# A fused attention and feed-forward layer: five x buffers at the front, weight tiles loaded two a slot, 16 early gate/up tiles

### What is the reference?

```python
def attn(x, Wq, Wk, Wv, Wfc):              # b, s, dm = 4, 8192, 1024
    h, hd = (16, 64)
    Q = (x @ Wq.T).reshape(b, s, h, hd)
    K = (x @ Wk.T).reshape(b, s, h, hd)
    V = (x @ Wv.T).reshape(b, s, h, hd)
    scores = jnp.einsum('bshd,bstd->bsht', Q, K) / math.sqrt(hd)
    attn = jax.nn.softmax(scores, axis=-1)
    out = jnp.einsum('bsht,bstd->bshd', attn, V).reshape(b, s, dm)
    return out @ Wfc.T

def ffn(x, w_gate, w_up, w_down):          # hidden 3072, int32 weights
    wg, wu = w_gate * (1 / 127.0), w_up * (1 / 127.0)
    wd = w_down * (1 / 127.0)
    gate = jnp.einsum('bsd,hd->bsh', x, wg)
    up = jnp.einsum('bsd,hd->bsh', x, wu)
    h = jax.nn.silu(gate) * up
    return jnp.einsum('bsh,dh->bsd', h, wd)

x = x + attn(layernorm(x), Wq, Wk, Wv, Wfc)
x = x + ffn(layernorm(x), w_gate, w_up, w_down)
```

### Which lines change?

- The first nine x tiles use five buffers, `xt[0:2]` and `xr[0:3]`, with a semaphore for each tile. Tiles 4 to 8 are issued one after the other after the second K weight half has landed, ahead of the V stores; the later tiles use `xt` with the parity swapped.
- On ScalarE `rstd(4)` and `rstd(5)` follow the eviction of product 15, and `rstd(6)` to `rstd(8)` the evictions of pairs of Q products.
- The first feed-forward input is loaded in slot (6, 1), the first 20 gate/up weight tiles two a slot in ten slots from (6, 4) to (7, 5), the second input in (7, 7). Before, (7, 0) and (7, 1) had all of them.
- 16 hidden tiles run within attention, from slot (7, 0) on, and not 14 from (7, 2) on; ScalarE does their SiLU ahead of the slot's rstd.

```diff
--- before.py
+++ after.py
@@ -173,6 +173,13 @@
 
         mk = sb("mk", [128, 2, 128])
 
+        def x_buf(m):
+
+            if m < 9:
+                return ((xt[0], None), (xt[1], None), (xr[0], None), (xr[1], None),
+                        (xr[2], None), (xt[0], 0), (xt[1], 1), (xr[0], 2), (xr[1], 3))[m]
+            return xt[(m + 1) % 2], m - 4 if m < 11 else m - 2
+
         def v_buf(s, b):
 
             if s == 0 and b >= 2:
@@ -217,8 +224,9 @@
         s_init = s_("init")
         s_const = s_("const")
         s_w = [s_(f"w{i}") for i in range(8)]
+
+        s_xf = [s_(f"xf{i}") for i in range(9)]
         s_xl = [s_(f"xl{i}") for i in range(2)]
-        s_xf = s_("xf")
         s_mask = s_("mask")
         s_xr = [s_(f"xr{i}") for i in range(3)]
         s_x1st = [s_(f"x1st{i}") for i in range(3)]
@@ -259,11 +267,13 @@
 
 
 
-        EARLY = 14
+        EARLY = 16
+
+        WGU_AT = [(6, 4), (6, 5), (6, 7), (6, 8), (7, 0), (7, 1), (7, 2), (7, 3), (7, 4), (7, 5)]
 
         def early_at(s, k):
 
-            n = (s - 7) * 9 + k - 2
+            n = (s - 7) * 9 + k
             return (n % 2, n // 2 * 2) if 0 <= n < EARLY else (None, None)
 
         with nc.Block() as blk:
@@ -300,23 +310,19 @@
                     sy.dma_start(rows, yt[n % 4][:]).then_inc(s_yst[n % 4], 16)
 
                 def load_x(m):
-                    if m in (2, 3):
-
-                        sy.dma_start(xr[m - 2][:],
-                                     x_in[m * 128:(m + 1) * 128, :]).then_inc(s_xf, 16)
-                        return
-                    if m >= 4:
-
-                        sy.wait_ge(s_xn, ln_no[1, m - 4 if m < 6 else m - 2] + 1)
-                    sy.dma_start(xt[m % 2][:],
-                                 x_in[m * 128:(m + 1) * 128, :]).then_inc(s_xl[m % 2], 16)
+                    buf, before = x_buf(m)
+                    if before is not None:
+                        sy.wait_ge(s_xn, ln_no[1, before] + 1)
+                    sy.dma_start(buf[:], x_in[m * 128:(m + 1) * 128, :]).then_inc(
+                        s_xf[m] if m < 9 else s_xl[(m + 1) % 2], 16)
 
                 def load_xr(m):
                     if m >= 3:
                         sy.wait_ge(s_xn, ln_no[2, m - 3] + 1)
                         sy.wait_ge(s_x1st[m % 3], 16 * (m // 3))
-                    elif m < 2:
-                        sy.wait_ge(s_xn, ln_no[1, m + 2] + 1)
+                    else:
+
+                        sy.wait_ge(s_xn, ln_no[1, (7, 8, 4)[m]] + 1)
                     rows = x_in[m * 128:(m + 1) * 128, :].rearrange("(i w) d -> w i d", w=16)
                     sy.dma_start(xr[m % 3][:], rows).then_inc(s_xr[m % 3], 16)
 
@@ -356,13 +362,12 @@
                         sy.dma_start(XT[i][64:72], one).then_inc(s_mask, 16)
 
                 sy.wait_ge(s_w[3], 16)
-                load_x(4)
-                load_x(5)
+                for m in range(4, 9):
+                    load_x(m)
                 for b in range(4):
                     store_v(0, b)
-                load_x(6)
                 load_v2(0)
-                for m in range(7, 11):
+                for m in (9, 10):
                     load_x(m)
                 for s, k in SLOTS:
                     if k in (1, 2, 3, 4) and s + 1 < 8:
@@ -381,18 +386,19 @@
                         m = 4 * (s - 1) + (k - 1) // 2
                         if 0 <= m < NT:
                             store_xn2(m)
-                    if (s, k) == (7, 0):
-
-                        sy.wait_ge(s_pj, 24 * 8)
+                    if (s, k) == (6, 1):
+                        load_x2(0)
                         sy.wait_ge(s_wgu, 16 * 24)
-                        load_x2(0)
-                        for h in range(12):
-                            load_wgu(h)
-                    if (s, k) == (7, 1):
-
-                        sy.wait_ge(s_S, 2 * 56)
-                        for h in range(12, 20):
-                            load_wgu(h)
+                    if (s, k) in WGU_AT:
+                        h = 2 * WGU_AT.index((s, k))
+
+                        if h < 12:
+                            sy.wait_ge(s_pj, 24 * 7 + 8 * (h // 4 + 1))
+                        else:
+                            sy.wait_ge(s_S, 2 * 56)
+                        load_wgu(h)
+                        load_wgu(h + 1)
+                    if (s, k) == (7, 7):
                         load_x2(1)
 
                 sy.wait_ge(s_AV, NU)
@@ -680,18 +686,15 @@
                     if m < 3:
                         rstd(m + 1)
                     evict_xT(m, 1, m)
-                for q in range(14):
+                for q in range(16):
                     evict_qkv(q)
                 rstd(4)
-                evict_qkv(14)
                 rstd(5)
-                evict_qkv(15)
-                rstd(6)
                 for i in range(4):
                     evict_qkv(16 + 2 * i)
-                    if i < 2:
-                        rstd(7 + i)
                     evict_qkv(17 + 2 * i)
+                    if i < 3:
+                        rstd(6 + i)
                     evict_xT(4 + i, 1, 4 + i)
                 for s, k in SLOTS:
                     u = unit_at(s, k)
@@ -702,14 +705,14 @@
                         evict_qkv(q)
                     if ln_tr_at(s, k):
                         evict_xT(ln_no[ln_tr_at(s, k)], *ln_tr_at(s, k))
+                    phase, tile = early_at(s, k)
+                    if phase == 0:
+                        silu(tile, pG[0])
+                        silu(tile + 1, pU[0])
                     if ln_stats_at(s, k):
                         rstd(ln_no[ln_stats_at(s, k)])
                     for q in chunks[2:3]:
                         evict_qkv(q)
-                    phase, tile = early_at(s, k)
-                    if phase == 0:
-                        silu(tile, pG[0])
-                        silu(tile + 1, pU[0])
                 for i in range(EARLY, 24 * 8):
                     silu(i, pG[i % 2])
 
@@ -717,12 +720,12 @@
             def _(v):
                 def stats(n, kind, m):
                     i = n % 4
-                    if kind == 1 and m in (2, 3):
-                        src = xr[m - 2]
-                        v.wait_ge(s_xf, 32)
-                    elif kind == 1:
-                        src = xt[m % 2]
-                        v.wait_ge(s_xl[m % 2], 16 * max(1, m // 2))
+                    if kind == 1:
+                        src = x_buf(m)[0]
+                        if m < 9:
+                            v.wait_ge(s_xf[m], 16)
+                        else:
+                            v.wait_ge(s_xl[(m + 1) % 2], 16 * ((m - 9) // 2 + 1))
                     else:
                         src = xr[m % 3]
                         v.wait_ge(s_res, 2 * m + 2)
@@ -852,10 +855,7 @@
                     gp.wait_ge(s_stat, n + 1)
                     if n >= 3:
                         gp.wait_ge(s_xT, n - 2)
-                    if kind == 1:
-                        src = xr[m - 2] if m in (2, 3) else xt[m % 2]
-                    else:
-                        src = xr[m % 3]
+                    src = x_buf(m)[0] if kind == 1 else xr[m % 3]
                     gp.tensor_scalar(xn[n % 3][:], src[:], nm[i][:, 0:1], rs[i][:, 0:1],
                                      ALU.add, ALU.mult).then_inc(s_xn, 1)
 
```

### Where does the old version spend its time?

How to read it: one execution, slowest core, us unless ns; L and a number is a source line. 1 busy time by engine, 2 the same in 40 slices (tenths; PEclk the granted TensorE clock), 3 DMA queues, 4 the chain that set the end, 5 groups by cost and what they waited for, 6 DMA issues and landing times.

```text
span 1660.6 us, 27326 instructions; the slowest of 8 cores (1648.8 to 1660.6 us)
## 1 busy us (share of the span) xinstructions
PE 1575.1 (95%) x9216; PEld 762.7 (46%) x9216; DVE 581.9 (35%) x1411; ACT 584.2 (35%) x1740; POOL 107.6 (6%) x127
## 2 busy tenths in 40 slices
PE   5489999999999986899999999999999999999998
PEld 2145555555554543444444444444444444444443
DVE  1137676776775674411211111111111111111111
ACT  3268787787886774410110110110110110110110
POOL 3001111111211110000000000000000000000000
PEclk9789999999999998999999999999999999999999
DMA  9937979777685687252102102102102102102001
GB/s 180 182 83 155 175 160 204 163 180 162 174 196 110 158 228 242 100 218 88 39 1 89 39 1 89 39 1 89 39 1 89 39 1 89 38 1 89 14 1 51
DMA packets 121734, 165.87 MB, mean 100 GB/s; under 512 B 73728, under 2 KB 81920, under 8 KB 119808
## 3 DMA queue, kind: packets, MB, share of 16 engines
q1 hardware_dynamic: 106368, 136.86, 28.5%
q0 software_dynamic: 15232, 27.27, 11.6%
HBM read 140.51 MB, written 69.21 MB: 126 GB/s over the span
## 4 chain that ended last, share of the span: by engine, by line
PE 88%; DMA 5%; SPq 4%; ACT 1%; issue 1%; DVE 0%; POOL 0%; ACTq 0%; DVEq 0%; POOLq 0%
PE pD L591 20%; PE pG L509 20%; PE pU L509 19%; PE pJ L457 17%; PE pF L499 6%; DMA WkS<-WkT 2%; SPq L337 2%; PE pT L476 2%; PE pS L467 1%; PE pX L436 1%; DMA d_V<-Vn 1%; SPq L273 1%; PE pO L486 1%; DMA xr<-x 1%; SPq L288 0%
## 5 line engine op out<-in xcount | busy, mean ns | idle before, releaser
L674 ACT ACTIVATE sg<-pG 128x512 bf16<-128x512 f32 x185 | 110.5, 597 | 802.5 <-PE pG L509 802.4
L509 PE MATMUL pG<-x2s,wgu 128*128 128x512 bf16 x1536 | 365.2, 381 | 11.9 <-ACT sg L674 10.9
L509 PE MATMUL pU<-x2s,wgu 128*128 128x512 bf16 x1536 | 363.8, 380 | 0.0
L591 PE MATMUL pD<-wds,hT 128*128 128x512 bf16 x1536 | 332.8, 379 | 0.0
L799 DVE SCALAR_TENSOR_TENSOR hT<-pU,sg 128x512 bf16<-128x512 f32 x185 | 127.8, 691 | 497.2 <-PE pU L509 497.2
L509 PEld LDWEIGHTS pG<-x2s,wgu 128*128 128x128 bf16 x1536 | 150.1, 98 | 193.3 <-issue 15.9
L591 PEld LDWEIGHTS pD<-wds,hT 128*128 128x128 bf16 x1536 | 150.3, 98 | 181.2
L509 PEld LDWEIGHTS pU<-x2s,wgu 128*128 128x128 bf16 x1536 | 150.3, 98 | 180.3 <-issue 1.8
L660 ACT ACTIVATE A<-pS,nmx 128x128 bf16<-128x128 f32 x512 | 180.0, 379 | 39.2 <-DVE nmx L746 38.4
L457 PE MATMUL pJ<-xnT,WqS 128*128 128x512 bf16 x512 | 123.7, 386 | 28.3 <-ACT QT L648 27.7
L842 DVE SCALAR_TENSOR_TENSOR yt<-pD,yt 128x512 f32<-128x512 f32 x64 | 44.2, 691 | 287.3 <-PE pD L591 287.3
(11 more groups left out here) (46 smaller groups left out, 839.8 us busy)
## 6 DMA issues: line engine op xcount, KB each, us to landing
xr<-x SPq DMA_DIRECT2D x34, 512.0 KB, 6.2
d_x<-xr SPq DMA_DIRECT2D x32, 512.0 KB, 8.2
yt<-d_x SPq DMA_DIRECT2D x32, 512.0 KB, 3.2
y<-yt SPq DMA_DIRECT2D x32, 512.0 KB, 4.1
xt<-x SPq DMA_DIRECT2D x30, 512.0 KB, 6.8
d_wgu<-wgu POOLq DMA_DIRECT2D x24, 512.0 KB, 9.6
wgu<-d_wgu SPq DMA_DIRECT2D x24, 512.0 KB, 16.8
V<-d_V SPq DMA_DIRECT2D x8, 1024.0 KB, 9.5
```

Of the source, the lines that this page charges most:

```text
L509: mm = t.matmul(bank[:], wgu[h][:, part, j * 128:(j + 1) * 128], x[:, :, j * 128:(j + 1) * 128], start=(j == 0), stop=(j == 7))
L591: mm = t.matmul(pD[n % 4][:], hT[k][:, tb * 128:(tb + 1) * 128], wds[k // 4][:, k % 4, half * 512:(half + 1) * 512], start=(k == 0), stop= ...
L674: a.activation(sg[i % 2][:], bank[:], AF.Silu, bias=0.0, scale=DEQ).then_inc(s_silu, 1)
```

### How long did it take before?

| | |
|---|---|
| median of 3 runs | 1658.0 us (1657.79 to 1661.99) |
| profiled execution | 1662.13 us |
| its span, slowest core | 1660.6 us |
| granted TensorE clock, by core | 0.981 to 0.984 |
| TensorE (PE) busy | 1575.1 us, 95% |
| ScalarE (ACT) busy | 584.2 us, 35% |
| VectorE (DVE) busy | 581.9 us, 35% |
| GpSimd (POOL) busy | 107.6 us, 6% |
| mean DMA traffic | 100 GB/s |

### Did it help?

Faster: a run takes 2.6% less time than it did.

The kernel after took 1615.49 us, against 1658.58 us before in the same comparison: ratio 0.9735, 95% interval [0.9716, 0.9754], 44 us (41 to 47) less. The prediction was 1618 us. Ratios leave out the slow executions, in which the cores of one die show a lower granted clock (one of the four after, 1844.98 us, at 0.85 to 0.86 on that die against over 0.99).

The account below looks back on a forecast made before the run. The prediction took TensorE, busy 1575.1 of 1660.6 us, to bound the kernel. From 1658 us it took 20 for the front and 21 for period 7, and added 1 for later weight loads: 1618 us, range 1607 to 1636.

Parts of the forecast that it names:

- The late x tile as the cause of the front's stall: Front: x6, issued at 72.58 us behind V stores, makes its statistics wait 24.53 us and holds up TensorE for 24.08 us.
- The new order on ScalarE as part of the remedy: Front: loosening ScalarE's order, where rstd(6) preceded the eviction of product 16, helps remove the wait; not priced apart.
- 20 us for the front: Front: first attention slot at about 83 us instead of 103.08, 20 us gained, as moved x loads compete with Wq.
- 17 us of idle time and 4 us of clock in period 7: Period 7: spreading 20 weight tiles, two more tiles filling TensorE and SiLU not behind rstd gain 21 us in all.
- 1 us charged for the later weight loads: After attention: later weight loads have some 7 us less TensorE work in front of them; 1 us lost.
- The other side: Front and period 6: both stalls only move, a new one of 4 us comes, 1662 us; within 0.3% 0.02, slower 0.03.

### Why was the prediction right?

It said 1618 us, and 1615.49 us were measured. The main cause of the measured 44 us: SyncE issues transfers in the order of its program, and at two places urgent transfers stood behind others that took long. An x tile stood behind eight V stores and in one of only two buffers (five buffers and the x loads ahead of the stores, alone, gained 26.8 us), and the xr load and the small stores stood behind 20 weight tiles in two bursts (spreading them, alone, gained 18.6 us). Each half was timed by itself: 23.4 us for the front (buffers, x loads, order on ScalarE), 21.3 us for the late part (weight tiles spread, 16 early hidden tiles, SiLU ahead of rstd). They add up to the whole.

- **The late x tile as the cause of the front's stall: right.** TensorE stood 24.08 us because ScalarE waited for the statistics of a tile, x6, issued at 72.58 us. With that tile issued at 39 us the first slot started at 73.79 and not at 103.08 us. Its buffer, the one of x4, had been free since 53.3 us, when x4 was normalized, so 19.3 us of its lateness were its place in the queue and the rest the lack of a buffer. Early loads with two buffers and five buffers with late loads weren't tried apart, so how the gain splits between the two stays open.
- **The new order on ScalarE as part of the remedy: not needed.** It (the first products of Q evicted ahead of rstd of x6) was counted in with the loads. Alone it gained 8.0 us, because TensorE got two products further and then stood for 23.33 us in front of the next transpose; with the loads early, the old order did as well (26.8 us gained with it, 23.4 us with the new one, intervals that overlap).
- **20 us for the front: right within its size (23.4 us measured), from two errors that nearly cancel.** The first slot was put at 83 us, since 1.5 MB moved forward would hold up the Q weights while the DMA engines are full. It came at 73.79: the second half of Wq cost one wait of 3.41 us. The other error is an omission: once the slot started that early, an eviction of the next V waited 4.40 us for V stores that SyncE was issuing until 76.4 us, and another 5.79 us for a store of that next V itself, which took 9.5 us to land where such stores before took 2.8. Of 29.3 us gained at the first slot, 22.5 were left at the first product with V.
- **17 us of idle time and 4 us of clock in period 7: right.** With equal matmuls, 852 of them, TensorE's idle time fell by 18.8 us and its busy time by 4.4 us, as the granted clock went from 0.94 to 0.99. With this late part alone the kernel gained 21.3 us.
- **What in the late part did it: mostly the spreading.** The prediction named two more causes, two more hidden tiles within attention and SiLU ahead of rstd, and didn't price them. In the run times they came to 2.7 us together (18.6 without them, 21.3 with them), which the intervals don't tell from nothing. The traces do tell it: over the same matmuls, last Q product to first down product, the eight cores took 151.7 to 154.7 us before, 135.5 to 137.4 with only the loads spread, and 129.6 to 133.0 with these two as well, so some 16 us against some 6. Which of the two gives how much of the 6 wasn't tried; 3.3 us of it are waits in the first two slots of period 7, where the hidden tiles now start.
- **1 us charged for the later weight loads: not seen.** No wait for a weight tile stands between the end of attention and the first down product in the trace after; with the late part alone there is one of 1.1 us.
- **The other side (both stalls only move): true of a small part of the front.** The 6.8 us between 29.3 and 22.5 were lost within two slots. Over the whole stretch up to the last Q product, which takes in period 6 with its weight tiles beside the V stores, it was 6.5 us, so nothing was lost there.

The Trainium skill, page "DMA: Bandwidth & Descriptors", section "Anatomy of one DMA — SWDGE (gpsimd) path", says that any wait for a semaphore happens on the issuing sequencer ahead of the dispatch. A trace agrees: with the second burst of weight tiles moved one slot later, SyncE's xr load, which waits for an x1 store issued at 601.18 us, went out at 620.99 us, as that store landed after 19.7 us, and the eight tiles behind it only from 621.62 us on. The delay of x6 was of another kind: its buffer was free from 53.3 us on, and it went out at 72.58, when SyncE was through with the stores ahead of it. The same page, section "Issuing engines are not separate DMA queues", calls the sequencer's time to start a transfer usually small beside the transfer. In the front it isn't: eight V stores of 128 KB each, in pieces of 128 bytes, kept SyncE from 40.4 to 72.5 us, up to 7.1 us for one, and the measurement decides. The pieces alone aren't the reason: two such stores at 109.2 us took SyncE 0.58 and 0.65 us. The mean busy share of the DMA engines was 1.20 and 1.07 in the two stretches from 40 to 80 us, and 0.22 from 100 to 120. No run shows which transfers made it that full, or that it is what held SyncE.

### What carries over to other kernels?

Look at what stands ahead of a late load in its issuer's program, not only at whether its buffer is free; if that is a row of stores that are slow to issue or a burst of tiles needed much later, put the urgent load ahead or spread the others, and expect the next transfer behind them to be the new wait. Cut both traces at the same matmul counts and subtract: that shows what was gained at each place and where it was given back. Do it on all cores for the runs of the parts too: here that told 6 us which the run times couldn't. When a stall ends 30 us early, look at what used to finish inside it; here V stores did.

### What did the runs show of the hardware?

- Moving one load ahead of a burst of eight 512 KB tiles and an input gained 9.0 us, while spreading all 20 tiles gained 18.6 us. The bytes are the same. A tile took 18.5 us in the median to land before, 12.5 with the second burst one slot later, 11.1 at two a slot with nothing else changed (590 to 650 us in all three), and 8.7 at two a slot in the kernel after (565 to 640 us).
- Issuing a store of 128 KB kept SyncE 0.58 to 0.65 us at 109 us, with the DMA engines' share at 0.22, and up to 7.1 us between 40 and 72 us, with the share above 1.
- A change of ScalarE's table costs 1.3 us here: the last activation ends at 661.81 us, the table load takes 1.28 us, and SiLU starts at 663.13. The Trainium skill, page "ScalarE: Activation LUTs", section "What ACT_TABLE_LOAD costs", gives about 1283 ns for the load, which agrees, and a drain of about 1380 ns besides, which this switch doesn't have.
- Eight matmuls of 512 columns took 3.57 us behind waits of 24.08, 9.14 and 4.04 us, and 1.89 us where no long wait was just ahead: the lower level of its clock, 1.2 GHz, against 2.4 GHz. In the front the granted clock was 0.56 from 60 to 80 us before and 0.83 after, and over the whole front the same 256 matmuls took 2.0 us less, on top of the idle time saved.
